# First attention: value sums of four rows placed behind the next row's turns and scores

## The diff under test

In TensorE's order `values` of the last four rows moves from in front of the turn of the next row to behind that turn and the scores two rows ahead, except in the middle row of a head. VectorE's `out_values` moves behind the bias and the edge sums of its step, with the same exception. ScalarE's copy of a row into the first slot of `pt` gets a wait for the value sums of the four rows before, where they now stand behind the turn.

```diff
                     if y < HH - 2:
-                        if t % GR == 0 and y:
+                        if y == HALF:
                             values(t // GR - 1)
-                        if y == HALF:
                             scores(n)
                             table_values(t // HALF - 1, 0)
                             table_values(t // HALF - 1, 1)
                         turn(t)
                         if y != HALF:
                             scores(n)
+                        if t % GR == 0 and y and y != HALF:
+                            values(t // GR - 1)
                         turn_near(t)
                         continue
...
-                    if y >= 2 and t % GR == 0 and t % HH:
+                    if split:
                         out_values(t // GR - 1)
                     bias(n)
                     if n >= 1:
                         edges(n - 1)
+                    if y >= 2 and t % GR == 0 and t % HH and not split:
+                        out_values(t // GR - 1)
...
                 def copy_turned(n):
+                    if n % GR == 0 and n % HALF:
+                        act.wait_ge(pv_done, n // GR)
                     for i in range(2):
                         act.wait_ge(turned, 2 * n + i + 1)
```

## What the kernel has to compute

```
attn = q @ k.T                                    # (b, 8, 1024, 1024), q scaled
attn = attn + take(q @ table_k.T, idx)            # idx: clipped distance, 15 x 15
attn = attn + take((k * scale) @ table_q.T, idx).T
attn = softmax(attn)
out  = attn @ v                                   # the value sums
out  = out + wsum(attn, idx) @ table_v            # weights summed by distance
```

## Baseline

| | before |
|---|---|
| time, median of 3 | 3655.56 us (3643.94 to 3658.68) |
| time of the profiled execution | 3646.46 us |
| its span | 3644.7 us |
| granted TensorE clock, mean share | 0.958 |
| PE busy | 3320.5 us (91%) |
| DVE busy | 1921.8 us (53%) |
| ACT busy | 1528.0 us (42%) |
| POOL busy | 1638.2 us (45%) |

### Its profile

One profiled execution on the slowest core, in us unless ns is written; L12 is line 12 of the kernel. 1 busy time (PEld: TensorE's weight loads), 2 busy tenths in 40 slices (PEclk: granted clock), 3 DMA queues, 4 the chain that ended last, 5 costly groups with the idle time before them and its releaser, 6 DMA issues. The chain is left out here.

```text
span 3644.7 us, 68402 instructions
## 1 busy us (share of the span) xinstructions
PE 3320.5 (91%) x25802; PEld 2466.6 (68%) x25802; DVE 1921.8 (53%) x3717; ACT 1528.0 (42%) x3149; POOL 1638.2 (45%) x1269
## 2 busy tenths in 40 slices
PE   5968999999999999999969999999599999999998
PEld 4844666666666565666645656566388888888887
DVE  5133656565666566655634444434455555555554
ACT  2125656565656556544614545455222222222221
POOL 0004546363636454644622334444455555555554
PEclk9977999999999999988979999999699999999999
DMA  4367374646555463724230001111335444544452
GB/s 160 136 168 202 101 193 109 169 129 156 139 154 134 151 154 132 164 64 99 74 84 29 27 27 52 45 36 49 119 103 140 126 124 114 137 124 123 120 133 64
DMA packets 344741, 415.67 MB, mean 114 GB/s; under 512 B 87240, under 2 KB 307640, under 8 KB 339824
## 3 DMA queue, kind: packets, MB, share of 16 engines
q1 hardware_dynamic: 329376, 383.50, 37.1%
q0 software_dynamic: 15040, 27.80, 4.3%
HBM read 287.92 MB, written 151.95 MB: 121 GB/s over the span
## 5 line engine op out<-in xcount | busy, mean ns | idle before, releaser
L1779 POOL TENSOR_TENSOR wr<-stage,wr 128x768 fp32r<-128x768 f32 x228 | 431.7, 1941 | 450.3 <-DVE wr L1890 450.3
L717 POOL TENSOR_TENSOR pr<-ug,wt 128x768 f32<-128x768 f32 (+5 forms) x192 | 243.5, 1268 | 708.6 <-DMA ug<-us 359.5
L1831 PE MATMUL pd<-wr,hr 128*128 128x384 f32 x2736 | 517.9, 337 | 12.1 <-DVE yo L1911 12.1
L1819 PE MATMUL pu<-xb,wr 128*128 128x512 f32 x2052 | 518.1, 397 | 1.4 <-DVE xb L1903 1.4
L1831 PEld LDWEIGHTS pd<-wr,hr 128*128 128x128 f32 x2736 | 485.1, 188 | 37.0 <-issue 19.0
L1871 ACT ACTIVATE hs<-pu,b1e 128x512 f32<-128x512 f32 x228 | 157.4, 691 | 661.6 <-PE pu L1819 661.6
L1819 PEld LDWEIGHTS pu<-xb,wr 128*128 128x128 f32 x2052 | 380.5, 189 | 72.1 <-DVE xb L1903 1.8
L872 ACT ACTIVATE pt<-ptp 128x512 f32<-128x512 f32 x512 | 274.9, 588 | 356.6 <-PE ptp L611 356.3
L756 DVE CUSTOM_DVE_ANT_0 pr<-ps_s,pr 128x1024 f32<-128x1024 f32 x256 | 312.9, 1224 | 186.1 <-PE ps_s L598 176.8
L713 POOL TENSOR_TENSOR pr<-ug,wt 128x32 f32<-128x32 f32 (+5 forms) x192 | 245.2, 1277 | 272.6 <-PE rtp L626 271.5
L1927 DVE CAST hr<-hs 128x512 fp32r<-128x512 f32 x228 | 175.8, 771 | 329.7 <-ACT hs L1871 329.6
(11 more groups left out here) (232 smaller groups left out, 5518.6 us busy)
## 6 DMA issues: line engine op xcount, KB each, us to landing
stage<-in_w SPq DMA_DIRECT2D x456, 192.0 KB, 2.6
ug<-us SPq DMA_DIRECT2D x1024, 60.0 KB, 2.2
us<-kk SPq DMA_DIRECT2D x96, 480.0 KB, 2.5
xg<-blank SPq DMA_DIRECT2D x132, 196.0 KB, 3.0
tvx<-tve SPq DMA_DIRECT2D x120, 192.0 KB, 3.3
xr<-xg SPq DMA_DIRECT2D x19, 784.0 KB, 4.4
qg<-qs SPq DMA_DIRECT2D x128, 96.0 KB, 2.8
us<-pt SPq DMA_DIRECT2D x16, 480.0 KB, 2.8
```

The source lines that it names most:

```text
L1779: pool.tensor_tensor(wr[:, LO, j % WRING], stage[:, j % SRING], wr[:, HI, j % WRING].bitcast(F32), ALU.subtract).then_inc(w_lo, 1)
L1819: mm = pe.matmul(pu[:, j % RING, :], wr[:, a, j % WRING, c, :], xb[:, i % 2, b, c, :], start=(n == 0), stop=(n == 3 * CT - 1))
L1831: mm = pe.matmul(pd[:, t, 0:C], hr[:, a, j % RING, t * P:(t + 1) * P], wr[:, b, j % WRING, CT:2 * CT, :], start=(q == 0 and n == 0), stop= ...
```

## On the chip

Change in run time: -0.38%.

| | before | after |
|---|---|---|
| time, median of 8 runs each | 3657.12 us (3643.94 to 3664.79) | 3641.24 us (3636.90 to 3646.74) |
| ratio, 95% interval | | 0.9962 (0.9943 to 0.9980) |
| time of the profiled execution, its span | 3646.46, 3644.7 us | 3636.90, 3635.2 us |
| granted TensorE clock | 0.958 | 0.957 |
| ACT, PE busy | 1528.0, 3320.5 us | 1518.0, 3329.4 us |

The account below looks back on a forecast made before the run. ScalarE was taken to set the pace of ordinary rows in the first attention. 48 groups at 0.31 us each give 15 us, 0.4% of 3655.6, hence 3641 us, range 3630 to 3654.

Parts of the forecast that it names:

- copy of the row before to turn: First attention: the turn starts 0.72 us after ScalarE's copy starts, so at 931.08 in the row before the sums.
- turn and scores, then the sums: TensorE, first attention: turn and scores occupy 2.02 us, so the value sums start at 933.10 instead of 931.47.
- sums to release of the copy: First attention: the waiting engine is released 3.75 us after the value sums start, so ScalarE's copy starts at 936.85.
- copy to exponential: ScalarE, first attention: the exponential comes 1.43 us after the copy, as in an ordinary row, at 938.28.
- exponential to exponential across the sums: ScalarE, first attention: the exponential behind the sums comes at 938.28 instead of 938.59, 0.31 us a group.
- The count of 48: The new place holds for rows 4, 8, 12, 20, 24 and 28 of each of 8 heads, 48 groups.
- The slower way: Delayed copy holds the next row's turn, scores and bias: 0.72 us a group, 35 us lost against 15, about 3676 us.
- VectorE's taking out lies off the path: First attention: VectorE's taking out moves behind the edge sums, off the path to the exponential; no size given.

## Review

### Why the prediction was right

**The main cause.** Four rows with their value sums became 0.3 us shorter, 15.67 to 15.37 us, in 48 groups: 14 us, where 13.9 us were measured (ratio 0.9962, 0.9943 to 0.9980). In the two profiled executions ScalarE's 48 steps from exponential to exponential across the sums took 326.0 us before and 311.8 after. No work went away. Before, the exponential behind the sums had to wait for sums, turn, scores and bias one after the other. Now turn, scores and bias run ahead of the sums or beside them, and in exchange ScalarE's copies of the turned row come behind the sums, because their slot in `pt` is still being read. The old chain from the start of the sums to the exponential was 7.12 us (931.47 to 938.59), the new one is 5.20 us (928.46 to 933.66), but the sums start later, behind the turn and the scores: 2.74 us after the copy of the row before (925.72 to 928.46) in place of 1.11 us (930.36 to 931.47). So of 1.92 us saved 1.63 are given back.

**Each step of the sum held.** The prediction added up the new chain from steps read off the kernel before:

| step | predicted | measured after |
|---|---|---|
| copy of the row before to turn | 0.72 us | 0.73 us |
| turn and scores, then the sums | 2.02 us | 2.01 us |
| sums to release of the copy | 3.75 us | 3.75 us |
| copy to exponential | 1.43 us | 1.45 us |
| exponential to exponential across the sums | 6.49 us | 6.50 us |

The predicted 6.49 us is 938.28 less 931.79, the time of the last exponential ahead of the sums. The count of 48 held too: ScalarE's wait for the value sums occurs 48 times.

Two points of the prediction need a word. It said that ScalarE stood still before until sums, turn, scores and bias were through; in the trace it stood still in pieces, 2.39 us ahead of its copy at 935.80 and 0.96 us ahead of the near-row copy at 937.84, and the exponential at 938.59 then came behind the bias (937.32, 1.23 us long). The chain is the same. And its ordinary 1.43 us from copy to exponential takes for granted that the near rows, turned behind the sums, are ready in time. They were, with 0.4 us to spare: with the wait for the slot taken away, the near rows were what ScalarE waited for, and four rows became 0.4 us shorter.

That the forecast of 3641 us met the median of 3641.24 to a fraction of a microsecond is luck: the interval of the ratio is 13.5 us wide, and the median before was 3655.56 us at the forecast and 3657.12 in the runs beside the change.

**What the new wait for a free slot costs is shown by taking it away.** With the 48 groups of value sums reading other data, so that the copy needed no wait, four rows took 14.97 us in place of 15.37, and the time was 0.9914 of before (0.9881 to 0.9948). ScalarE then stood still 3.04 us at the copy of the near rows, whose turn is issued behind the sums. So one wait stands behind the other, and removing the first is worth 0.4 us, not the 3.44 us that the trace writes beside it. With the turn of the near rows moved ahead of the sums instead and the wait kept, the sums started 0.59 us later and so did the exponential; the time was 1.0033 of before (1.0014 to 1.0052). The end of the sums is what sets the copy.

The Trainium skill, PSUM — Partial Sum Buffer, section "Engine vs sequencer instructions", says that ScalarE's queue is strictly first in, first out. The trace agrees: the bias for the exponential at 933.66 was taken beside the sums (928.64, 1.22 us long), and the exponential still came behind the copy that waited until 932.21. The Trainium skill, Perfetto Trace Analysis, section "Optimization Strategy", says that the same gap repeating on the engine that should be saturated can mean too little memory for the next tile, in the number of buffers or the size of tiles. The trace agrees in part: ScalarE waited 48 times, 3.43 us each, for a slot that was still being read, but with that wait away it stood still 3.04 us for another reason, so the gap is not the price of the buffer.

**The slower way did not come about.** It was that the late copy delays the next row's turn, scores and bias as well. The next exponential came at 936.62, 2.96 us behind the one at 933.66: an ordinary row.

**One sentence was right only for the whole change:** that VectorE's taking out lies off the path. In the changed kernel it does; VectorE then idles 2.08 us ahead of the next bias. But it does so only together with TensorE's new order. VectorE's part alone, in the old order, made the kernel slower, 1.0056 of before (1.0028 to 1.0083): the 0.85 us of taking out fell between edge sums and a bias with no gap, and the exponentials there went from 2.96 to 3.35 us apart in the group looked at (medians of 3.22 to 3.50 by the row). TensorE's and ScalarE's parts without VectorE's gave 1.0063 (1.0042 to 1.0084): the bias stood behind a taking out that waited for the sums, and four rows took 16.07 us. So one half loses about 20 us, the other 23, and the two together win 14: the gain belongs to neither half alone.

**By groups all kernels fit.** Groups of four rows, against 15.67 us before, times 48, as a share of the 3651.96 us that before took beside the last four:

| kernel | us a group | by groups | measured ratio |
|---|---|---|---|
| the change | 15.37 | 0.996 | 0.9962 |
| VectorE's part alone | 15.92 to 16.07 | 1.003 to 1.005 | 1.0056 |
| TensorE's and ScalarE's parts without VectorE's | 16.07 | 1.005 | 1.0063 |
| the wait gone, sums of other data | 14.97 | 0.991 | 0.9914 |
| near rows ahead of the sums | 15.96 | 1.004 | 1.0033 |

Left open: the spans of the two profiled executions differ by 9.5 us, less than 14. ScalarE's exponentials show where. From row 1 to row 31 of the eight heads together they took 1111.5 us before and 1097.3 after, 14.2 us less. The seven changes of head took 399.0 us before and 403.0 after, single ones between 1.3 us less and 2.6 us more, and the first bias of the stage came 0.8 us later in the execution after (308.35 and 309.16 us). What sets those was not tried, and one execution of each kernel does not show whether the change has a part in it.

### What to carry to other kernels

Where work is moved in one engine's order, write down for each engine in the loop what stands behind the moved work afterwards, and compare the two chains to the instruction that sets the pace: a wait that vanishes from one engine may come back as a wait for a buffer on another, and the difference of the chains is the gain. The length written beside a wait is not what its removal brings, since the next wait in that engine's order may end almost as late; price it by what comes second. Parts of a change on coupled engines need not add up, so a part that looks harmless is priced in the order in which it will stand.

### What was not expected of the hardware

Nothing new of the chip itself. Of the records: ScalarE's waits for the turned and near rows summed to 412.6 us before and 417.0 us after although the kernel became faster, because instructions that follow one another without a wait overlap in the records (the near-row copy starts 0.97 us after copies of 1.09 us, at 933.18 behind 932.21), and a lost overlap is not counted as idle time. Nor was the 0.14 us that ScalarE waited before for the bias (938.45 to 938.59).
